# The two expert stages of a graph attention and mixture-of-experts kernel: a loop over eight tiles against stages written out tile by tile

## The chip, the cores and the metric

One core of one Trainium2 chip. The metric is the device time of one execution in microseconds (us); lower is better. The kernel has one launch and the core works alone, so there are no collectives and no other cores in the profile.

## What is computed

The reference has two layers with residual connections over x of shape (8, 1024, 128), that is 8192 tokens of 128 features:

```python
x = x + gnn(layernorm(x), adj, Wq, Wk, Wv, Wo, bo)          # 8 heads of 16, softmax over masked scores
x = x + ffn(layernorm(x), gate_w, gate_b, w1, w2, w3)

# ffn, for one token x:
probs = softmax(x @ gate_w + gate_b)                          # 16 experts
top_probs, top_idx = top_k(probs, 2); top_probs /= top_probs.sum()
hidden_e = silu(x @ w1[e]) * (x @ w2[e])                      # 128 -> 256
out = sum over the two chosen e of top_prob_e * (hidden_e @ w3[e])   # 256 -> 128
```

The change touches the second layer alone. There every token goes to two of the 16 experts.

## The kernel before, in words

The program runs its stages one after the other. Each stage is a block of five instruction streams (SP, PE, ACT, DVE, POOL), and each block ends with all engines meeting. The stages are `prepare` (layer norm, q, k, v), then for a first group of five graphs and a second group of three: `attention`, `combine` (output projection, second layer norm, gate logits) and `route`. `route` gives each token two rows, called slots, in a buffer in HBM that is sorted by expert and padded so that a tile of 128 slots belongs to one expert. The expert number of each tile stands in the SBUF tensor `grp.expert`. The group of five graphs has 96 slot tiles, the group of three has 64. After that come `experts` for group 0 (96 tiles), `experts` for group 1 (64 tiles), and `finish`, which adds the gathered expert rows to x and stores the output.

In `experts` a tile goes through these steps, named by the functions in the code:

- SP: `load` (L1022) brings the tile's rows from HBM into one of eight buffers `x_in`; `store` (L1027) writes the result `y` back. There are two buffers `y`.
- PE: `turn_x` (L1061) transposes the tile into the single buffer `x_ps`; `up` (L1068) multiplies with both first matrices of the tile's expert into `h_ps` (a 128x512 product in fp32, which runs as two matmuls, each with its own weight load); `turn_hidden` (L1077) makes two transposes into `t_ps`; `down` (L1087) multiplies with the third matrix into `y_ps` (four matmuls).
- ACT: `copy_x` (L1101) copies `x_ps` to `xT`, `gate_up` (L1108) makes the silu, `copy_hidden` (L1115) copies `t_ps` to `hT`.
- DVE: `multiply` (L1126) makes `hidden`, `copy_y` (L1134) copies `y_ps` to `y`.
- POOL does other work beside it: in the stage of group 0 it scatters the rows of group 1 to their slots (L963), in the stage of group 1 it gathers the results of group 0 (L982, 80 indirect DMAs). The 48 gathers of group 1 run in `finish`.

What sets the order of the work is the helper `staggered` (L593). At step i an engine handles tile i - lag in each of its functions. On PE a step is: `up` of tile i-1, `turn_x` of tile i, `down` of tile i-3, `turn_hidden` of tile i-2, in this order. `staggered` writes the first eight steps out, then makes a loop (`Fori`, L611) whose body holds eight steps, and writes the last steps out after it. In the loop the tile number is a register, so each wait on a semaphore compares with a value that the engine's sequencer works out first:

```python
with eng.Fori(peeled // unroll, count // unroll) as m:
    if before:
        before(unroll * m)
    for r in range(unroll):
        step(unroll * m + r, r, False)
```

PE has to know the expert of a tile to address its matrices. In the steps that are written out, `expert_of` (L1053) reads one number into a register before each `up` and each `down`. In the loop, `load_experts` (L1044) reads ten numbers at the head of each pass, by the argument `before`. There are 11 passes in group 0 and 7 in group 1. The four engines SP, PE, ACT and DVE each have their own loop of this form.

Of the kernel before, what the change touches and what calls it, by code (L numbers as in the profile page):

```python
# [17 lines left out]
E, HID = 16, 256  # L18
# [968 lines left out]
def experts(nc, t, grp, pool_work):  # L987
# [3 lines left out]
    KH = HID // P  # L991
    XRING = 8
    UP, DOWN = 1, 3
    slots = grp.slot_tiles
    ctx = ExitStack()
    with ctx:
# [21 lines left out]
        def _(sp):  # L1018
# [9 lines left out]

            staggered(sp, slots, ((0, load), (5, store)), XRING)
            for p in range(2):  # L1030
# [7 lines left out]
        def _(pe):  # L1038
            numbers = {}

            def load_experts(i):

                least = i - DOWN
                _, values = nc.values_load_multi_w_load_instructions(  # L1044
                    grp.expert[0:1, bass.ds(least, XRING + DOWN - UP)], engines=(mybir.EngineType.PE,),
                    min_val=0, max_val=E - 1,
                    skip_runtime_bounds_check_because="route() takes the least of its count and the last expert")
                numbers.clear()
                numbers.update({k - DOWN: value for k, value in enumerate(values)})

            def expert_of(n, r, stage):
                if isinstance(n, int):
                    return pe.value_load(grp.expert[0:1, n:n + 1], min_val=0, max_val=E - 1)  # L1053

                return numbers[(r + stage) % XRING - stage]

# [6 lines left out]
            def up(n, r, early):  # L1063
                p, e = r % 2, expert_of(n, r, UP)
                pe.wait_ge(xT_done, n + 1)
                if early > 1:
                    pe.wait_ge(hidden_done, n - 1)
                nc.tensor.matmul(h_ps[p][:, :], xT[p][:, :], t.w12[:, e, :], start=True, stop=True)\  # L1068
                    .then_inc(h_done, 1)
# [11 lines left out]
            def down(n, r, early):  # L1081
                p, e = r % 2, expert_of(n, r, DOWN)
                pe.wait_ge(hT_done, n + 1)
# [7 lines left out]
            pe.wait_ge(t.weights_loaded, 16 * (2 + KH))  # L1091
            staggered(pe, slots, ((UP, up), (0, turn_x), (DOWN, down), (2, turn_hidden)), XRING, load_experts)

        @block.scalar
        def _(act):
# [20 lines left out]

            staggered(act, slots, ((0, copy_x), (1, gate_up), (2, copy_hidden)), XRING)

        @block.vector
        def _(dve):  # L1120
# [14 lines left out]

            staggered(dve, slots, ((1, multiply), (3, copy_y)), XRING)

# [153 lines left out]
```

## Time and profile before

| | |
|---|---|
| median of three runs | 1925.46 us (1919.99 to 1925.63) |
| profiled execution: span from first to last instruction | 1924.2 us |
| own time of the profiled execution | not given apart from its span; the three timed runs lie from 4.2 us below the span to 1.4 us above it |
| stage `experts`, group 0, first transpose to last result copied | 1451.6 to 1676.1 us |
| stage `experts`, group 1, the same | 1680.5 to 1835.1 us |
| busy share over the span: PE, DVE, ACT, POOL | 77%, 53%, 43%, 33% |

The profile is one execution, recorded by the hardware. Its times are microseconds from the first instruction. PE are the matmuls, PEld the weight loads, PEldq the other instructions of PE's sequencer (register instructions, waits, branches), and ACTq, DVEq and SPq the same for the other engines. "Idle before" is the time in which an engine did nothing before an instruction, and the name behind the arrow is what ended it. "issue" means that nothing which the profile shows was waited for.

### The profile page before, as it was taken

The page shows a single profiled execution, that of the slowest core. Times are in us where ns is not written, and L with a number is a line of the kernel's source. Part 1 is how long each engine was busy: PE and PEld are TensorE (multiplying, and loading weights), DVE is VectorE, ACT ScalarE, POOL GpSimd, SP SyncE. Part 2 cuts the span into 40 slices and gives each one's busy share as a digit, 9 for nine tenths or more (in the row PEclk, how much of TensorE's full clock was granted, in tenths as well). Part 3 has the DMA queues.
Part 4 walks back from the last instruction along what each step waited for, and adds up shares of the span by engine and source line. Part 5 has one row for each costly group of instructions (what it writes and reads, how often), then busy time and mean ns, then how long its engine had stood idle before and what let it go on. Part 6 is the DMA issues. An engine that isn't in the chain of part 4 may idle for free. (4 is left out here: it accounts for less than half of the span.)

```text
span 1924.2 us, 35816 instructions
## 1 busy us (share of the span) xinstructions
PE 1488.9 (77%) x10472; PEld 779.3 (41%) x10473; DVE 1015.6 (53%) x2370; ACT 833.9 (43%) x1677; POOL 641.6 (33%) x506
## 2 busy tenths in 40 slices
PE   5524899999999999966068999999756888788810
PEld 3410344444444444456004444444443555455500
DVE  7615766766676667047377666763083222222252
ACT  4440355555555555721204555556413444343400
POOL 1335323232323330022067884210026300077066
PEclk9755799999999999986559999999868999998955
DMA  3688453805407210030583255101142212233132
GB/s 102 229 246 160 86 200 111 167 29 89 132 17 137 67 34 18 23 97 22 83 159 100 93 104 137 34 17 34 59 153 88 77 57 58 60 103 106 58 86 74
DMA packets 162942, 178.25 MB, mean 93 GB/s; under 512 B 14480, under 2 KB 117776, under 8 KB 162832
## 3 DMA queue, kind: packets, MB, share of 16 engines
q1 hardware_dynamic: 116752, 134.74, 27.6%
q10 hardware_dynamic: 37888, 25.17, 5.3%
q0 software_dynamic: 8192, 16.79, 3.0%
q8 instruction: 78, 1.28, 0.3%
q14 instruction: 32, 0.26, 0.0%
HBM read 113.74 MB, written 62.91 MB: 92 GB/s over the span
## 5 line engine op out<-in xcount | busy, mean ns | idle before, releaser
L517 DVE CUSTOM_DVE_ANT_0 dump<-s_ps,mask 128x1024 bf16<-128x1024 f32 x512 | 617.9, 1224 | 299.3 <-PE s_ps L423 194.6
L554 ACT ACTIVATE probs<-st_ps 128x512 f32<-128x512 f32 x1024 | 553.2, 598 | 497.2 <-PE st_ps L451 494.8
L423 PE MATMUL s_ps<-kpack,qpack 96*128 96x512 bf16 x1024 | 335.4, 412 | 114.0 <-DMA kpack<-parts_dram 91.0
L446 PE MATMUL st_ps<-qpack,kpack 120*128 120x512 bf16 x1024 | 395.2, 386 | 31.6 <-ACT probs L554 23.6
L451 PE MATMUL st_ps<-identb,mask 128*128 128x128 bf16 x4096 | 398.8, 219 | 0.0
L376 POOL TENSOR_SCALAR mask<-adj_in 128x1024 bf16<-128x1024 int32 x64 | 232.2, 3628 | 478.0 <-DVE rowmax L517 380.3
L451 PEld LDWEIGHTS st_ps<-identb,mask 128*128 128x128 bf16 x4096 | 318.1, 98 | 157.3 <-issue 4.4
L466 PE MATMUL pv_ps<-probs,vbuf 128*32 128x512 f32 x2048 | 270.3, 605 | 0.0
L1068 PE MATMUL h_ps<-w,xT 128*128 x320 | 192.7, 686 | 53.4 <-issue 49.2
L982 POOL DMA_INDIRECT y_rows<-ys_dram,slot x128 | 140.1, 1095 | 266.7 <-POOLq L50 168.5
L1126 DVE TENSOR_TENSOR hidden<-h_ps,silu 128x256 f32<-128x256 f32 x160 | 67.9, 425 | 281.5 <-ACT silu L1108 261.4
L446 PEld LDWEIGHTS st_ps<-qpack,kpack 120*128 120x128 bf16 x1024 | 98.9, 97 | 266.2 <-ACT probs L554 209.1
L423 PEld LDWEIGHTS s_ps<-kpack,qpack 96*128 96x128 bf16 x1024 | 76.3, 100 | 172.3 <-DMA kpack<-parts_dram 91.8
L963 POOL DMA_INDIRECT xs_dram<-xn,slot x128 | 123.0, 961 | 53.9 <-issue 36.9
L1101 ACT ACTIVATE xT<-x_ps 128x128 f32<-128x128 f32 x160 | 44.5, 278 | 220.1 <-PE x_ps L1061 220.1
L1087 PEld LDWEIGHTS y_ps<-w,hT 128*128 128x128 f32 x640 | 90.5, 204 | 53.9 <-issue 53.8
L1087 PE MATMUL y_ps<-w,hT 128*128 x640 | 105.2, 290 | 2.3 <-ACT hT L1115 2.2
L685 POOL TENSOR_TENSOR x<-x,bo_row 128x128 f32<-128x128 f32 (+1 forms) x64 | 27.0, 455 | 233.0 <-DMA gb_row<-in_L_ffn_gate_b_dram 233.0
L1068 PEld LDWEIGHTS h_ps<-w,xT 128*128 128x128 f32 x320 | 51.5, 202 | 85.0 <-issue 84.9
L466 PEld LDWEIGHTS pv_ps<-probs,vbuf 128*32 128x32 f32 x2048 | 40.3, 108 | 90.9 <-ACT probs L554 51.1
L382 POOL COPY mask<-mask 128x1024 bf16 (+1 forms) x64 | 63.7, 1039 | 39.7 <-PE st_ps L451 39.4
L773 DVE RECIPROCAL rsum<-a_ps 128x32 f32<-128x32 f32 x16 | 5.7, 353 | 129.0 <-PE a_ps L703 129.0
(117 smaller groups left out, 1176.0 us busy)
## 6 DMA issues: line engine op xcount, KB each, us to landing
adj_in<-in_adj_dram SPq DMA_DIRECT2D x64, 512.0 KB, 5.2
vbuf<-v_dram ACTq DMA_DIRECT2D x32, 512.0 KB, 4.3
parts_dram<-parts SPq DMA_DIRECT2D x8, 1536.0 KB, 6.1
qpack<-parts_dram SPq DMA_DIRECT2D x48, 256.0 KB, 9.4
kpack<-parts_dram SPq DMA_DIRECT2D x48, 256.0 KB, 19.9
x_in<-xs_dram SPq DMA_DIRECT2D x160, 64.0 KB, 1.8
ys_dram<-y SPq DMA_DIRECT2D x160, 64.0 KB, 1.6
v_dram<-vpad SPq DMA_DIRECT2D x8, 1024.0 KB, 8.2
```

The costliest lines, as they stand in the source:

```text
L376: nc.gpsimd.tensor_scalar(mask1[:, q, :], adj_in[:, q, :], 0.0, MASKED, ALU.is_le, ALU.mult)\
L423: last = nc.tensor.matmul(s1_ps[:, slot, kk * HALF:(kk + 1) * HALF], qpack[0:SROWS, b2, h, tile * P:(tile + 1) * P], kpack[0:SROWS, b2, h, ...
L446: nc.tensor.matmul(out, kpack[0:AROWS, b2, h, kt * P:(kt + 1) * P], qpack[0:AROWS, b2, h, hf * HALF:(hf + 1) * HALF], start=True, stop=Fal ...
L451: last = nc.tensor.matmul(st_ps[:, slot, qt * P:(qt + 1) * P], mask2[:, hf, qt, kt * P:(kt + 1) * P], t.identb[:, :], start=False, stop=(q ...
L466: last = nc.tensor.matmul(pv_ps[j * VW:(j + 1) * VW, :], vbuf[g][:, kt, j, :], probs[:, u % P_RING, :], start=(kt == 0), stop=(kt == TPB - 1))
L517: nc.vector.tensor_tensor_reduce(out=dump[:, u % 2, :], in0=s1_ps[:, slot, :], in1=mask1[:, qt, :], scale=1.0, scalar=-3e38, op0=ALU.add, ...
L554: nc.scalar.activation(probs[:, u % P_RING, :], st_ps[:, slot, :], ACT.Exp, scale=SCALE)\
L963: pool.indirect_dma_start(self.grp.xs_dram[:, :], bass.IndirectOffsetOnAxis(ap=self.t.slot[:, tile, j:j + 1], axis=0), self.t.xn2[:, tile, ...
L982: pool.indirect_dma_start(self.t.y[:, tile, j, :], None, self.grp.ys_dram[:, :], bass.IndirectOffsetOnAxis(ap=self.t.slot[:, tile, j:j + 1 ...
L1068: nc.tensor.matmul(h_ps[p][:, :], xT[p][:, :], t.w12[:, e, :], start=True, stop=True)\
L1087: last = nc.tensor.matmul(y_ps[p][:, :], hT[p][:, k * P:(k + 1) * P], t.w3[:, e, k, :], start=(k == 0), stop=(k == KH - 1))
L1126: nc.vector.tensor_tensor(hidden[p][:, :], h_ps[p][:, HID:], silu[p][:, :], ALU.mult)\
```

## The change

`experts` no longer calls `staggered`. SP, PE, ACT and DVE each get a plain Python loop over all steps of the stage, so the program holds every tile's instructions one after another, without branch. Tile numbers are constants, and so are the values that the waits compare with. On PE the expert numbers are read eight at a time, the first eight ahead of the stage's first step and the others at steps 4, 12, 20 and so on, each for the block of eight tiles that begins four steps later. `expert_of` and its reads of one number are gone. The number of multi-number reads is 1 + 11 in group 0 and 1 + 7 in group 1. All arithmetic, buffers, DMAs and the order of the functions within a step are as they were.

```diff
--- before.py
+++ after.py
@@ -990,6 +990,7 @@
     rows = lambda dram: dram.rearrange("(t p) d -> t p d", p=P)
     KH = HID // P
     XRING = 8
+    LOADED = 8
     UP, DOWN = 1, 3
     slots = grp.slot_tiles
     ctx = ExitStack()
@@ -1026,7 +1027,10 @@
                 sp.wait_ge(y_copied, n + 1)
                 sp.dma_start(rows(grp.ys_dram)[n], y[p][:, :]).then_inc(stored[p], 16)
 
-            staggered(sp, slots, ((0, load), (5, store)), XRING)
+            for i in range(slots + 5):
+                for lag, stage in ((0, load), (5, store)):
+                    if 0 <= i - lag < slots:
+                        stage(i - lag, (i - lag) % XRING, i - lag)
             for p in range(2):
                 sp.wait_ge(stored[p], 16 * (slots // 2))
 
@@ -1036,23 +1040,15 @@
 
         @block.tensor
         def _(pe):
-            numbers = {}
-
-            def load_experts(i):
-
-                least = i - DOWN
+            expert = {}
+
+            def load_experts(first):
+
                 _, values = nc.values_load_multi_w_load_instructions(
-                    grp.expert[0:1, bass.ds(least, XRING + DOWN - UP)], engines=(mybir.EngineType.PE,),
-                    min_val=0, max_val=E - 1,
+                    grp.expert[0:1, first:first + LOADED], engines=(mybir.EngineType.PE,), min_val=0, max_val=E - 1,
                     skip_runtime_bounds_check_because="route() takes the least of its count and the last expert")
-                numbers.clear()
-                numbers.update({k - DOWN: value for k, value in enumerate(values)})
-
-            def expert_of(n, r, stage):
-                if isinstance(n, int):
-                    return pe.value_load(grp.expert[0:1, n:n + 1], min_val=0, max_val=E - 1)
-
-                return numbers[(r + stage) % XRING - stage]
+                for k, value in enumerate(values):
+                    expert[first + k] = value
 
             def turn_x(n, r, early):
                 pe.wait_ge(x_loaded[r], 16 // XRING * (n - r) + 16)
@@ -1061,7 +1057,7 @@
                 nc.tensor.transpose(x_ps[:, :], x_in[r][:, :], t.ident[:, :]).then_inc(x_turned, 1)
 
             def up(n, r, early):
-                p, e = r % 2, expert_of(n, r, UP)
+                p, e = r % 2, expert[n]
                 pe.wait_ge(xT_done, n + 1)
                 if early > 1:
                     pe.wait_ge(hidden_done, n - 1)
@@ -1079,7 +1075,7 @@
                 last.then_inc(turned, 1)
 
             def down(n, r, early):
-                p, e = r % 2, expert_of(n, r, DOWN)
+                p, e = r % 2, expert[n]
                 pe.wait_ge(hT_done, n + 1)
                 if early > 1:
                     pe.wait_ge(y_copied, n - 1)
@@ -1089,7 +1085,13 @@
                 last.then_inc(y_done, 1)
 
             pe.wait_ge(t.weights_loaded, 16 * (2 + KH))
-            staggered(pe, slots, ((UP, up), (0, turn_x), (DOWN, down), (2, turn_hidden)), XRING, load_experts)
+            load_experts(0)
+            for i in range(slots + DOWN):
+                if i % LOADED == LOADED // 2 and i + LOADED // 2 < slots:
+                    load_experts(i + LOADED // 2)
+                for lag, stage in ((UP, up), (0, turn_x), (DOWN, down), (2, turn_hidden)):
+                    if 0 <= i - lag < slots:
+                        stage(i - lag, (i - lag) % XRING, i - lag)
 
         @block.scalar
         def _(act):
@@ -1114,7 +1116,10 @@
                     act.wait_ge(y_done, n - 1)
                 nc.scalar.activation(hT[p][:, :], t_ps[p][:, :], ACT.Copy).then_inc(hT_done, 1)
 
-            staggered(act, slots, ((0, copy_x), (1, gate_up), (2, copy_hidden)), XRING)
+            for i in range(slots + 2):
+                for lag, stage in ((0, copy_x), (1, gate_up), (2, copy_hidden)):
+                    if 0 <= i - lag < slots:
+                        stage(i - lag, (i - lag) % XRING, i - lag)
 
         @block.vector
         def _(dve):
@@ -1133,7 +1138,10 @@
                     dve.wait_ge(stored[p], 8 * (n - p))
                 nc.vector.tensor_copy(y[p][:, :], y_ps[p][:, :]).then_inc(y_copied, 1)
 
-            staggered(dve, slots, ((1, multiply), (3, copy_y)), XRING)
+            for i in range(slots + 3):
+                for lag, stage in ((1, multiply), (3, copy_y)):
+                    if 0 <= i - lag < slots:
+                        stage(i - lag, (i - lag) % XRING, i - lag)
 
 
 def finish(nc, t, groups, out, gathers):
```

The order of the instructions shows what the sequencers get. First PE, one tile of the loop, before (ISA and REGISTER_ALU rows are instructions of the sequencer alone; `h_ps` is the product of `up`, `x_ps` the transpose of `turn_x`):

```order
L1065 ISA
L1067 ISA
L1068 ISA
L1068 MATMUL h_ps_0<-w,xT_0 128x512
L1058 ISA
L1060 ISA
L1061 MATMUL x_ps<-ident,x_in_0 128x128
L1083 ISA
L1085 ISA
L1087 ISA
L1087 MATMUL y_ps_0<-w,hT_0 128x128
```

The same place in the changed kernel, to the end of the tile:

```order
L1064 ISA
L1064 MATMUL h_ps_0<-w,xT_0 128x512
L1057 MATMUL x_ps<-ident,x_in_0 128x128
L1083 ISA
L1083 MATMUL y_ps_0<-w,hT_0 128x128
L1083 ISA
L1083 MATMUL y_ps_0<-w,hT_0 128x128
L1073 MATMUL t_ps_0<-ident,hidden_0 128x128 x2
```

Of the rows for the sequencer only those that work out a matrix's address stay; those that work out a wait's value are gone. Next ACT, one tile of the loop, before:

```order
L1098 ISA
L1100 ISA
L1101 ACTIVATE xT_0<-x_ps 128x128
L1105 ISA
L1107 REGISTER_ALU
L1108 ACTIVATE silu_0<-h_ps_0 128x256
L1112 ISA
L1114 ISA
L1115 ACTIVATE hT_0<-t_ps_0 128x256
```

And in the changed kernel, two tiles:

```order
L1103 ACTIVATE xT_0<-x_ps 128x128
L1110 ACTIVATE silu_0<-h_ps_0 128x256
L1117 ACTIVATE hT_0<-t_ps_0 128x256
L1103 ACTIVATE xT_0<-x_ps 128x128
L1110 ACTIVATE silu_0<-h_ps_0 128x256
```

Nothing stands between the activations any more. Last PE where the expert numbers are read, before, at the head of the loop:

```order
L1077 MATMUL t_ps_0<-ident,hidden_0 128x128 x2
L611 UNCONDITIONAL_BRANCH
L611 ISA
L1044 TENSOR_LOAD expert
L1065 REGISTER_ALU
L1067 ISA
L1068 ISA
```

And in the changed kernel, at step 4:

```order
L1083 MATMUL y_ps_0<-w,hT_0 128x128
L1073 MATMUL t_ps_0<-ident,hidden_0 128x128 x2
L1047 TENSOR_LOAD expert
L1064 ISA
L1064 MATMUL h_ps_0<-w,xT_0 128x512
```

The read stands in the same place within a step as before, between `turn_hidden` and `up`, in the middle of a block of eight tiles instead of at its head. Over the whole program the order has 841 more rows on PE, 282 on ACT, 186 on DVE and 184 on SP.

## Rows read from the trace of the kernel before

**Rows 1.** The page: the chain that ended last, by line.
```profile
POOL y_rows L982 3%; DMA y_rows<-ys_dram,slot 0%; DVE x L1165 0%; POOLq L1145 0%; DVEq L1145 0%; PEldq L1145 0%
```
**Rows 2.** The waits from 1240 us on: who waited for whom, us, times, longest.
```profile
ACT xT L1101 <- PE x_ps L1061: 220.1, 160, 19.7
...
POOL y_rows L982 <- PEq L1145: 59.8, 1, 59.8
...
PE h_ps L1068 <- issue: 49.2, 24, 2.9
```
**Rows 3.** The timeline of PE where pass 1 of group 0 begins: start, us.
```profile
1467.91 0.27 PE L1061 MATMUL x_ps<-ident,x_in 128*128 128x128 f32 x1
...
1468.56 0.38 PE L1077 MATMUL t_ps<-ident,hidden 128*128 128x128 f32 x2
1471.41 1.12 PE L1068 MATMUL h_ps<-w,xT 128*128 x2 [2.47 <-issue]
1472.37 0.27 PE L1061 MATMUL x_ps<-ident,x_in 128*128 128x128 f32 x1
...
1473.28 1.12 PE L1068 MATMUL h_ps<-w,xT 128*128 x2
```
**Rows 4.** PE's reads of expert numbers, ten and one at a time: ns min/median/max.
```profile
L1053 PEldq TENSOR_LOAD <-expert x32: 296/302/502, 1451.6 to 1832.8; - x32
L1044 PEldq TENSOR_LOAD <-expert x18: 2430/2486/2740, 1468.6 to 1810.7; - x18
```
**Rows 5.** The loop's own instructions on PE: ns min/median/max.
```profile
L611 PEldq FUSED_REGOPS  x18: 68/68/73, 1468.4 to 1810.6; - x18
...
L611 PEldq COMPARE_BRANCH  x18: 76/208/231, 1486.8 to 1829.1; - x18
```
**Rows 6.** Passes of the loop, group 0, busy time by engine, and PEclk, the granted clock.
```profile
1471.41:1490.17 18.76, 15.45 (x73) 9.08 (x73) 5.07 (x16) 7.43 (x24) 14.19 (x16) 1.00 0.36 112
...
1546.24:1563.87 17.63, 14.98 (x73) 9.08 (x73) 4.99 (x16) 7.54 (x24) 0.00 (x0) 1.00 0.21 59
...
1619.19:1638.11 18.92, 16.27 (x73) 10.12 (x73) 4.98 (x16) 7.54 (x24) 0.00 (x0) 0.91 0.19 55
...
sum 184.37, PE 156.87 PEld 95.65 DVE 49.98 ACT 75.24 POOL 30.00; mean PE 15.69 PEld 9.57 DVE 5.00 ACT 7.52 POOL 3.00
```
**Rows 7.** The timeline of ACT in the loop, same stretch as rows 3.
```profile
1472.76 0.28 ACT L1101 ACTIVATE xT<-x_ps 128x128 f32<-128x128 f32 x1 [3.40 <-PE x_ps L1061]
```
**Rows 8.** The timeline of PE in steps written out, with single reads.
```profile
1454.42 0.42 PE L1061 MATMUL x_ps<-ident,x_in 128*128 128x128 f32 x1
1455.30 1.70 PE L1068 MATMUL h_ps<-w,xT 128*128 x2 [0.46 <-ACT xT L1101]
...
1459.21 0.27 PE L1061 MATMUL x_ps<-ident,x_in 128*128 128x128 f32 x1
...
1461.16 0.27 PE L1061 MATMUL x_ps<-ident,x_in 128*128 128x128 f32 x1
...
1463.48 0.27 PE L1061 MATMUL x_ps<-ident,x_in 128*128 128x128 f32 x1
```
**Rows 9.** The timeline of ACT, same stretch as rows 8.
```profile
1454.88 0.28 ACT L1101 ACTIVATE xT<-x_ps 128x128 f32<-128x128 f32 x1 [2.54 <-PE x_ps L1061]
...
1459.52 0.28 ACT L1101 ACTIVATE xT<-x_ps 128x128 f32<-128x128 f32 x1 [1.30 <-PE x_ps L1061]
```
**Rows 10.** Six passes of the loop, group 1, the same, summed.
```profile
sum 114.36, PE 98.50 PEld 60.78 DVE 29.85 ACT 45.23 POOL 60.36; mean PE 16.42 PEld 10.13 DVE 4.98 ACT 7.54 POOL 10.06
```
**Rows 11.** The page, DMA issues: the stores of y, us to landing.
```profile
ys_dram<-y SPq DMA_DIRECT2D x160, 64.0 KB, 1.6
```
**Rows 12.** The page: PE's instruction counts, and the queue of its instruction fetches.
```profile
PE 1488.9 (77%) x10472; PEld 779.3 (41%) x10473; DVE 1015.6 (53%) x2370; ACT 833.9 (43%) x1677; POOL 641.6 (33%) x506
...
q8 instruction: 78, 1.28, 0.3%
```
**Rows 13.** Waits of PE's weight loads in attention, 224 to 830 us.
```profile
PEld st_ps L446 <- issue: 11.5, 12, 4.1
```

## The prediction

> **What bounds the kernel now.** I read the chain that ended last first. It is short: behind the last gather on POOL stands the end of the expert stage of group 1, and the chain names little beyond L982 [rows 1]. So the question is what sets the length of the two expert stages. The waits of that part answer it. POOL's first gather in `finish` waits 59.8 us for PE, so the 80 gathers of the stage of group 1 are done long before it ends, and a shorter stage ends the kernel sooner by the same amount. PE idles 49.2 us ahead of `h_ps` on "issue", in 24 stretches of up to 2.9 us: it waits for its own sequencer, not for data. ACT waits 220.1 us for `x_ps`, so ACT has room [rows 2].
>
> The timeline shows both patterns [rows 3]. From the `x_ps` at 1472.37 back to the product at 1471.41 are 0.96 us and on to the next product at 1473.28 are 0.91 us, so one tile takes 1.87 us. Ahead of 1471.41 PE idles 2.47 us. In that hole lies the read of ten expert numbers: 2.49 us in the median, 18 times, against 0.30 us for one number [rows 4]. The read starts at 1468.6, when PE starts its last transposes at 1468.56 [rows 3, 4]. The loop's own instructions are small beside it: a branch of 0.21 us and a register instruction of 0.07 us [rows 5]. An undisturbed pass of eight tiles takes 17.63 us, so it has 17.63 - 8 x 1.87 = 2.7 us beyond its tiles [rows 6].
>
> **Term 1, the tile.** What runs round and sets 1.87 us is a ring of two engines: `x_ps` starts, ACT copies it, PE takes the copy for the next product, and 0.96 us after that comes the next `x_ps`. In the loop ACT's copy starts at 1472.76, 0.39 us after `x_ps`, and takes 0.28; it ends at 1473.04 and the product follows at 1473.28, 0.24 later [rows 3, 7]. The sum is 0.39 + 0.28 + 0.24 + 0.96 = 1.87. The steps that are written out at the head of the stage have constants in their waits, as the change has everywhere. There ACT's copy starts 0.31 us after `x_ps` (1459.21 to 1459.52), and a product whose sequencer was not held up by reads starts 0.14 us after the copy's end (1455.16 to 1455.30) [rows 8, 9]. The new ring is 0.31 + 0.28 + 0.14 + 0.96 = 1.69 us. It cannot shrink much more, since PE itself has 0.96 us from product to `x_ps`, and from `x_ps` to the start of the last transposes it was 0.65 (1467.91 to 1468.56), 1.61 in all before the second transpose [rows 3]. The bounds are 1.63 and 1.87; I take 1.69, since it is made of measured links. Eight tiles save 8 x 0.175 = 1.40 us.
>
> **Term 2, the read.** It is moved to the middle of a block, but it stays in PE's instruction stream between the transposes and the next product, so it is no more hidden than before. It reads eight numbers instead of ten. From 0.30 for one and 2.49 for ten, one number more costs 0.243 us and eight cost 2.00 [rows 4]. The sequencer needs about 0.3 us from the end of the read to the product: the read from 1468.6 to about 1471.1 is followed by the product at 1471.41 [rows 3, 4]. Before it, the read began 0.69 us after `x_ps` (1467.91), with the branch, its register instructions and two wait values ahead of it [rows 3, 5]. Without these it can begin about 0.5 us earlier, and PE works off what is queued in the meantime. So the product comes 0.15 + 2.00 + 0.3 = 2.45 us after `x_ps`, where it comes 0.73 after it in a tile without read: 1.7 us. The bounds are 1.4 (the read begins still earlier) and 2.3 (as late as now). I take 1.65. The excess of a pass falls from 2.7 to 1.65, and a block of eight saves 1.40 + 1.05 = 2.45 us. With 18 passes before and 18 reads after, besides the first ones, that is 44 us. The Trainium skill (Runtime: NRT & Kernel Launch, section on instruction fetch mechanics) states about 200 ns for each register that a TENSOR_LOAD reads, even in bulk. By that figure eight numbers would take 1.6 us and the term would grow by some 7 us; the rows here say 243 ns for each, and they decide.
>
> **Term 3, the written-out ends.** The steps with single reads take 1.95 and 2.32 us (1459.21, 1461.16, 1463.48) [rows 8] against 1.69. Some seven such steps at each head and the last three steps save an estimated 3 us for each stage, 6 us in all. The first read of eight numbers stands ahead of the first transpose. It is hidden by the first load of `x_in`, which needs nearly as long; I charge 0.3 us for each stage, which is 0.6.
>
> **Term 4, the clock.** TensorE's granted clock is 1.00 in some passes and about 0.91 in others, which means that part of such a pass ran at 1.2 instead of 2.4 GHz, and it is the passes with a mean below 1 that take around 18.9 us (for one: 18.92, beside 17.63) [rows 6]. Sixteen passes take 184.37 + 114.36 = 298.73 us, against 16 x 17.65 = 282.4 [rows 6, 10]. Of the 16.3 us between them 1.1 belong to the first pass, which has a clock of 1.00 and lost its time elsewhere [rows 6]. The other 15 us are the price of the low clock. What PE did before the clock fell was to idle 2.5 to 2.9 us at the read. After the change that idle time is 1.4 to 1.5 us (the product comes 2.4 us after `x_ps`, and the transposes end 1.03 after it). The trace has no such hole of that size inside a stage. I take it that all 15 us come back; the bounds are 0 and 15.
>
> **Sum.** 44 + 6 - 0.6 + 15 = 65 us. From the profile's span this is 1924.2 - 65 = 1859; the median of the runs stands 1.3 us above that span, so the forecast is **1860 us**.
>
> **What costs nothing.** SP, ACT and DVE lose register instructions and branches; they wait for PE in each step, so this counts only where ACT stands in the ring. The stores of `y` take 1.6 us to land and the two buffers give them two tiles, 3.4 us from now on, against 1.6 + 0.3 for the copy + about 0.2 to issue [rows 11]. If that cover is gone, DVE's copy and then `down` are late next. POOL's gathers have 59.8 us of room and lose about 27 of them.
>
> **The rivals.**
> (a) *The clock keeps falling at the reads.* For it: 1.4 us of idle time is still a hole in each block. Against it: about half of it is gone, and in five of ten passes of group 0 even the larger hole had no fall behind it. Then terms 1 to 3 stay: 1875 us.
> (b) *The tile does not get shorter.* The ring loses its links, but something else holds 1.87 us, for instance the stores' round trip beside the gathers, or PE's own 1.61 us and more. For it: the 1.69 is put together from steps that never ran undisturbed one after another. Then the blocks save 18 x 1.05 = 19 us, the ends 3, and the clock 0 to 15: between 1888 and 1903 us, 1895 in the middle.
> (c) *Slower: code that is fetched too late.* The loop's code stays in place, while the written-out code must come in all the way. PE's queue for it moved 1.28 MB in 78 packets, 16.4 KB each, for 10472 + 10473 = 20945 matmuls and weight loads [rows 12]. The stages have 18 of these and some four other instructions per tile, 3600 in all, about 14 packets. ACT, DVE and SP add 652 rows of the order, which I put at 5 packets more. The kernel gets slower if each of the 19 costs over 65 / 19 = 3.4 us. The longest idle time of PE's weight loads on issue in attention, where the code is long too, was 4.1 us [rows 13]; at that price it is 78 us lost and 1938 us. Against it: those 12 idle times sum to 11.5 us in 600 [rows 13]. The skill's same page and section says that crossing such a boundary is mostly hidden; by that rule (c) costs next to nothing, and the trace agrees so far as those 11.5 us go.
> (d) *No change within the measurement*: the read would have to cost as much for eight numbers as for ten, the ring not shrink and the clock stay. 1920 us.
>
> **How the numbers follow.** Forecast 0.61, (a) 0.18, (b) 0.15, (c) 0.03, (d) 0.03 (of it 0.01 faster by over 0.3%). Faster than 0.3%, which is about what a measurement of this kernel can tell from no change: 0.95; within 0.3%: 0.02; slower: 0.03. The forecast's own bounds are 1850 (the shorter ring, an earlier read) and 1870 (less of the clock comes back, a ring of 1.75). With (a) the range reaches to 1884; it leaves (b), (c) and (d) out, which are 0.21.
>
> **What would show it.** Right: the period of `x_ps` in a block is 1.69 us, ACT's copy starts 0.31 after it; 20 reads with a median of 2.00 us; PE idles about 1.4 us ahead of one product in eight; the granted clock stays 1.00 from the third tile of each stage on; the stages last about 188 and 126 us. Wrong: a period above 1.8 us, reads of 2.4 us, a clock of 0.9, idle time on issue at places other than the reads, or DVE's copy of `y` waiting for stores.

## The result, and the profile after

The changed kernel takes 1838.56 us in the median of four runs (1836.69 to 1842.52), and the kernel before 1925.1, also in the median of four. The ratio is 0.9553, with a 95% interval of 0.9523 to 0.9583. The gain of 86.5 us is larger than the 65 forecast, and the time lies below the range of 1850 to 1884. The profiled execution has a span of 1837.6 us.

The waits of PE during the two stages come first (engine, tile, line, what was waited for: us in total, times, longest). They answer to the "issue" row of [rows 2]:

```profile
PE x_ps L1057 <- DMA x_in<-xs_dram: 20.0, 4, 14.0
PE y_ps L1083 <- ACT hT L1117: 2.2, 4, 0.6
PE h_ps L1064 <- ACT xT L1103: 2.1, 5, 0.5
PE h_ps L1064 <- issue: 0.6, 3, 0.3
```

The 49.2 us on issue have become 0.6 (the two stages alone are shown here). Most of the 20.0 us for `x_in` are the first loads of the stages, 14.0 us for the longest of them. The reads themselves (ns min/median/max) answer to [rows 4]:

```profile
L1047 PEldq TENSOR_LOAD <-expert x20: 587/592/776, 1454.2 to 1723.8; - x20
```

Eight numbers take 0.592 us, where the sum had charged 2.00. The timeline of PE around one read (start, us, line, operation) answers to [rows 3]:

```profile
1477.05 0.27 PE L1057 MATMUL x_ps<-ident,x_in 128*128 128x128 f32 x1
...
1478.02 1.12 PE L1064 MATMUL h_ps<-w,xT 128*128 x2
1478.98 0.27 PE L1057 MATMUL x_ps<-ident,x_in 128*128 128x128 f32 x1
...
1479.75 1.07 PE L1064 MATMUL h_ps<-w,xT 128*128 x2
1480.66 0.27 PE L1057 MATMUL x_ps<-ident,x_in 128*128 128x128 f32 x1
...
1481.43 1.07 PE L1064 MATMUL h_ps<-w,xT 128*128 x2
1482.34 0.27 PE L1057 MATMUL x_ps<-ident,x_in 128*128 128x128 f32 x1
```

and ACT's, same stretch, to [rows 7] and [rows 9]:

```profile
1477.36 0.28 ACT L1103 ACTIVATE xT<-x_ps 128x128 f32<-128x128 f32 x1 [0.63 <-PE x_ps L1057]
...
1479.29 0.28 ACT L1103 ACTIVATE xT<-x_ps 128x128 f32<-128x128 f32 x1 [0.88 <-PE x_ps L1057]
...
1480.97 0.28 ACT L1103 ACTIVATE xT<-x_ps 128x128 f32<-128x128 f32 x1 [0.63 <-PE x_ps L1057]
```

A tile without read takes 1.68 us (1478.98 to 1480.66, and on to 1482.34). Its links are 0.31 us from `x_ps` to ACT's copy, 0.28 for the copy, 0.18 to the product at 1479.75 and 0.91 to the next `x_ps`. The one step in eight that holds the read takes 1.93 us (1477.05 to 1478.98): the product comes 0.97 us after `x_ps` in place of 0.77, and 0.96 lie behind it in place of 0.91. A block of eight therefore takes 13.7 us where nothing disturbs it (up to 14.3 elsewhere), where a pass took 17.63 [rows 6]. The inner parts of both stages, as busy us by engine (PE, PEld, DVE, ACT, POOL), granted clock, DMA share and GB/s, answer to [rows 6] and [rows 10]:

```profile
1460.00:1625.00 165.00, 163.53 (x850) 107.02 (x849) 59.68 (x190) 89.83 (x286) 42.11 (x44) 1.00 0.32 92
1640.00:1745.00 105.00, 104.12 (x549) 68.86 (x547) 37.40 (x121) 56.61 (x182) 68.75 (x73) 1.00 0.44 121
```

The granted clock is 1.00 in both, the higher of its two levels (2.4 GHz). PE is busy 99% of the time. Only the start of a stage is slow: from 1456 to 1460 us, after PE has waited 14.0 us for the first load, the granted clock is 0.50, and the first two tiles take 2.8 and 2.7 us (2.85 and 2.42 before). In some of the runs below (e5, e7, v3) four tiles are slow there, so about 2 us of a difference between two profiles can come from it.

The page's rows on the two instruction queues (packets, MB, share) and its chain answer to [rows 12] and [rows 1]:

```profile
q8 instruction: 90, 1.47, 0.3%
q14 instruction: 43, 0.35, 0.1%
...
POOL y_rows L982 3%; DMA y_rows<-ys_dram,slot 0%; DVE x L1173 0%; POOLq L1153 0%; DVEq L1153 0%; PEldq L1153 0%
```

Before, the second of these queues had:

```profile
q14 instruction: 32, 0.26, 0.0%
```

The written-out code came in with 12 more packets on the one queue and 11 more, of half the size, on the other, and no idle time of PE on issue in the stages is longer than 0.3 us. The chain still ends as before: `finish` is reached sooner and takes about what it took.

**Where the 86.5 us came from.** From first transpose to last copied result the stages took 224.5 and 154.6 us and now take 171.8 (1455.9 to 1627.7) and 116.8 (1633.1 to 1749.9), which is 90.5 less. The stages begin 4.3 us later than in the profile of before; the stages ahead of them are the same code, and over the profiles of this study their end varies by as much (the first read begins between 1450.5 and 1455.5 us). With 1.0 us more between the two stages and 1.4 us less behind the second, this gives the 86.6 us between the two spans.

| part | forecast | measured | how |
|---|---|---|---|
| tile | 25 | 26 | 144 tiles x (1.866 - 1.683) |
| read | 19 | 44 | 18 blocks x (2.7 - 0.25) |
| clock | 15 | 15 | no fall in the stages |
| ends | 6 | about 5 | what is left of the 90.5, net of steps that now wait for `x_in` |

### The profile page after: what moved, and what is told of

Read it like the earlier page. It is cut to its first block and busy times, and to the rows that moved or that the text cites. A ratio compares the mean times of both kernels' runs of the same rounds, so it can differ in the third digit from the quotient of the medians.

```text
span 1837.6 us, 33389 instructions
## 1 busy us (share of the span) xinstructions
PE 1448.9 (79%) x10472; PEld 765.9 (42%) x10472; DVE 1016.7 (55%) x2370; ACT 833.0 (45%) x1677; POOL 640.4 (35%) x506
## 5 line engine op out<-in xcount | busy, mean ns | idle before, releaser
L1064 PE MATMUL h_ps<-w,xT 128*128 x320 | 176.0, 632 | 3.5 <-ACT xT L1103 2.1
L1083 PEld LDWEIGHTS y_ps<-w,hT 128*128 128x128 f32 x640 | 84.2, 191 | 46.4 <-issue 45.9
L1083 PE MATMUL y_ps<-w,hT 128*128 x640 | 98.7, 277 | 2.2 <-ACT hT L1117 2.2
L536 DVE COPY qpack<-s_ps 24x4096 bf16 (+1 forms) x16 | 36.8, 2297 | 64.2 <-PE s_ps L433 64.2
```

The source lines that it names most:

```text
L1083: last = nc.tensor.matmul(y_ps[p][:, :], hT[p][:, k * P:(k + 1) * P], t.w3[:, e, k, :], start=(k == 0), stop=(k == KH - 1))
```

## The experiments

Each edit is to the changed kernel unless it says otherwise. "Block" is the time of eight tiles from `x_ps` to `x_ps`. Each kernel ran two to four times (e9 once), and each ratio is to runs of the kernel before that were made beside it, whose medians lie between 1922.6 and 1926.1 us. So the ratios compare two rows of different groups better than the medians do.

| kernel | median us | ratio to before, 95% |
|---|---|---|
| changed | 1838.56 | 0.9523 to 0.9583 |
| e1: ten numbers, as the loop read them | 1891.51 | 0.9782 to 0.9882 |
| e2: ten numbers from a multiple of eight | 1846.34 | 0.9547 to 0.9647 |
| e3: eight numbers from 8k + 5 | 1861.39 | 0.9625 to 0.9725 |
| e4: before's loop, two reads of eight | 1893.13 | 0.979 to 0.989 |
| e5: ACT in its loop again | 1845.14 | 0.9551 to 0.9606 |
| e6: read at the head of the block | 1836.53 | 0.9503 to 0.9573 |
| e7: first reads alone | 1834.84 | 0.9496 to 0.9563 |
| e8: DVE and SP in their loops again | 1843.25 | 0.9539 to 0.9606 |
| e9: reads of many shapes | 1842.2 (one run) | no interval |
| e10: before's loop, `turn_x` first | 1917.63 | 0.9935 to 0.9989 |
| v1: `turn_x` first | 1837.72 | 0.9517 to 0.9554 |
| v2: v1, read behind `up` | 1840.43 | 0.9538 to 0.9575 |
| v3: store two steps later | 1835.72 | 0.9492 to 0.9553 |
| v4: v2 and v3 together | **1820.52** | 0.9416 to 0.9482 |

### What a read costs: e1, e2, e3

The shortfall of the sum is in the read, so the first question was why ten numbers took 2.49 us and eight take 0.59. The loop's reads began at tile number 8m - 3, the new ones begin at a multiple of eight. e1 reads ten from 8k + 5, e2 ten from 8k, e3 eight from 8k + 5 (with the starts moved, e1 and e3 have 11 later reads in group 0 and 7 in group 1 as before, and one short read more in each). The lines that differ, without those for the length:

```diff
-                    load_experts(i + LOADED // 2)
+                    load_experts(i + 1, LOADED + 2)               # e1
+                    load_experts(i + LOADED // 2, LOADED + 2)     # e2
+                    load_experts(i + 1)                           # e3
```

> Question of the first four runs: why does a read of eight expert numbers take 0.59 us where I expected 2.00? The changed kernel differs from the kernel before in three things: the address is a constant and not a register, it starts at a multiple of eight numbers (32 bytes), and it is eight numbers, not ten. This run: written out as the change has it, but each read takes ten numbers from 8k+5, as the loop did, at a constant address. Theory A (count or start decides): the reads take about 2.4 us, a pass gets 1.8 us longer, the kernel some 33 us slower than the changed one, about 1872 us, and the granted clock begins to fall at the reads again. Theory B (the register in the address decides): reads stay at about 0.65 us and the kernel at 1839 to 1841 us.

> As the run with ten numbers from 8k+5, but the ten start at a multiple of eight, 8k. If the count (more than eight) decides: reads of about 2.4 us, about 1872 us. If the start decides: about 0.65 us for each read and 1839 to 1841 us. If the register in the address decides: the same 0.65 us.

> Written out, eight numbers for each read, but from 8k+5 and not from 8k. If the start (a 32-byte border inside the read) decides: reads of 2.0 us or, if the read is cut at the border, twice a fast read, about 1.0 us; the kernel 1850 to 1865 us. If the count or the register decides: 0.59 us and 1839 us.

The reads in e1, then e2, then e3 (ns min/median/max, first and last start):

```profile
L1047 PEldq TENSOR_LOAD <-expert x22: 595/2461/2688, 1451.6 to 1789.6; - x22
```

```profile
L1047 PEldq TENSOR_LOAD <-expert x20: 593/1080/1335, 1451.7 to 1729.7; - x20
```

```profile
L1047 PEldq TENSOR_LOAD <-expert x22: 597/1946/2054, 1453.8 to 1759.9; - x22
```

The same ten numbers cost 2.46 us or 1.08, by where they begin, and eight cost 1.95 or 0.59. So the price per number that the sum used, 0.243 us, is right for a read from 8k + 5 (ten minus eight: 0.26 each) and wrong for one from 8k. Neither forecast for e2 came true as it stood: the start decides most of the price, but the ten take 1.08 us and not 0.65, and the kernel 1846 us and not 1839 to 1841; e9 below has the reason. In e3 the step with the read takes 3.3 to 3.5 us (once 3.75) and an undisturbed block 15.06; with reads of about 2.0 us the kernel lands at 1861, within 2 us of the forecast of 1860. e1 shows the clock as well. Its busy rows, beside those of e3 (columns as above):

```profile
1460.00:1610.00 150.00, 132.49 (x640) 87.67 (x639) 44.18 (x142) 66.11 (x213) 40.05 (x42) 0.92 0.28 81
1670.00:1725.00 55.00, 47.34 (x230) 30.68 (x228) 15.98 (x51) 24.25 (x78) 41.59 (x45) 0.93 0.41 111
```

```profile
1460.00:1610.00 150.00, 136.01 (x708) 89.21 (x707) 49.25 (x157) 74.51 (x239) 41.66 (x44) 1.00 0.30 88
1670.00:1725.00 55.00, 49.64 (x262) 33.12 (x263) 17.50 (x58) 26.81 (x86) 41.59 (x45) 1.00 0.46 122
```

and the waits of PE in e1:

```profile
PE h_ps L1064 <- issue: 34.8, 19, 2.2
```

e1 has the changed kernel's constants in all its waits, and the clock is at 0.92 again, with idle stretches of up to 2.2 us at the reads. A block with a fall takes 17.1 to 17.5 us there, one without 15.6 to 15.8. In e3 the clock stays at 1.00. From e1 down to e3 are 30 us; 0.5 us for each of 18 reads are 9 of them, and the other 21 go with the falls: 14 blocks by 1.5 us. They are also why e1 takes 1891 us where 1872 were forecast: that forecast had the reads right and named the falls, but gave them no price.

### Address in a register, or where it begins: e4

Ten from 8m - 3 in the loop had a register in the address too. e4 keeps before's loop and replaces the read by two reads of eight from 8m - 8 and 8m, addressed by a register:

```diff
-                    grp.expert[0:1, bass.ds(least, XRING + DOWN - UP)], ...
+                for back in (XRING, 0):
+                        grp.expert[0:1, bass.ds(i - back, XRING)], ...
```

> The kernel before with its loop, but the read of ten numbers from 8k+5 is replaced by two reads of eight from 8k-8 and 8k, both at an address in a register. If the register decides: each takes 2.0 us, a pass gets 1.5 us longer, 1950 us. If the count or the start decides: each takes 0.6 us, 1.2 in all against 2.49; a pass gets 1.3 us shorter, and the granted clock falls less often: 1925 - 18 x 1.3 = 1902 us, and down to 1887 us if all 15 us of the clock come back.

```profile
L1045 PEldq TENSOR_LOAD <-expert x36: 586/609/726, 1469.5 to 1780.7; - x36
```

A read with a register in its address takes 0.609 us, nearly the 0.592 of one without, so the register is not what made the old read slow. Passes go from 17.63 to about 16.6 us (tile still 1.87) and the clock is nearly whole, with one fall:

```profile
1460.00:1610.00 150.00, 134.25 (x639) 81.20 (x637) 43.70 (x140) 66.35 (x212) 39.28 (x41) 0.99 0.26 79
1670.00:1725.00 55.00, 49.38 (x238) 29.79 (x237) 15.96 (x51) 24.91 (x80) 41.59 (x45) 1.00 0.41 111
```

The time, 1893 us, lies within the 1887 to 1902 forecast. So a third of the gain, 30 us, is to be had in the loop by reads that begin at a multiple of eight alone.

### What a read costs, by shape: e9

My theory by then was that groups of eight are read at once. The rival was a smaller group, 16 bytes or four numbers. e9 reads each tile's number once, in pieces of sixteen shapes, each on a line of its own:

```diff
-                if i % LOADED == LOADED // 2 and i + LOADED // 2 < slots:
-                    load_experts(i + LOADED // 2)
+                if i == 5 and slots > 8:
+                    expert.update(zip(range(8, 12), ...values_load...(grp.expert[0:1, 8:12], **many)[1]))
+                elif i == 9 and slots > 12:
...
```

> The changed kernel with its reads cut in other ways, each on a line of its own, so that each shape has its price: 8-11, 12-19, 20-23, 24-25, 26-33, 34, 35-39, 40-55, 56-62, 63, 64-72, 73-79, 80-87, 88-91, 92-93, 94-95 (numbers of the tiles from which and to which a read goes). Theory: a read is fast only for whole groups of eight that start at a multiple of eight, 0.59 us for the first group; all else costs 0.30 us for the first number and 0.243 for each further one: four from 8 about 1.0 us, eight from 12 about 2.0, eight from 26 about 2.0, nine from 64 about 0.84, sixteen from 40 about 0.9. Rival (the fast way is a span of 16 or 32 bytes wherever it starts at a multiple of its size): four from 8 and four from 20 about 0.45 us, eight from 12 about 0.9.

In order, the rows are four numbers from 8, eight from 12, two from 24, eight from 26, five from 35, sixteen from 40, seven from 56, one from 63, and seven from 73:

```profile
L1093 PEldq TENSOR_LOAD <-expert x2: 333/340/348, 1461.1 to 1642.0; - x2
L1095 PEldq TENSOR_LOAD <-expert x2: 588/648/709, 1468.0 to 1648.8; - x2
...
L1099 PEldq TENSOR_LOAD <-expert x2: 545/547/549, 1488.6 to 1669.5; - x2
L1101 PEldq TENSOR_LOAD <-expert x2: 2032/2052/2072, 1492.2 to 1673.1; - x2
...
L1105 PEldq TENSOR_LOAD <-expert x2: 1295/1318/1341, 1509.1 to 1690.1; - x2
L1107 PEldq TENSOR_LOAD <-expert x2: 1116/1119/1122, 1518.5 to 1699.4; - x2
L1109 PEldq TENSOR_LOAD <-expert x2: 1082/1120/1157, 1546.2 to 1727.4; - x2
L1111 PEldq TENSOR_LOAD <-expert x2: 304/306/307, 1559.2 to 1739.9; - x2
...
L1115 PEldq TENSOR_LOAD <-expert x1: 1820/1820/1820, 1576.7 to 1576.7; - x1
```

The rival's rule won, at lower prices than it named: eight from 12, a start that is a multiple of four and not of eight, take 0.65 us (0.9 forecast), and four from 20 take 0.336 (0.45). Each shape ran once or twice. From a start that is a multiple of four numbers, the first four cost 0.34 us and each further four about 0.26 (sixteen: 0.34 + 3 x 0.26 = 1.12). What is left over costs 0.24 to 0.26 us for each number (seven from 56: 0.34 for four, 0.78 for the other three; e2's ten: 0.59 and two by 0.24). A read that starts elsewhere pays the price of single numbers all the way, even where whole groups lie inside it: eight from 26 take 2.05 us, and seven from 73 take 1.82.

The Trainium skill (Runtime: NRT & Kernel Launch, section on instruction fetch mechanics) gives about 200 ns for each register of a TENSOR_LOAD even in bulk. It speaks of loads from HBM; these are from SBUF. Only the starts off a multiple of four come near its figure (243 to 260 ns for each number); sixteen numbers in 1.119 us are 70 ns each. The Trainium skill (DMA: Bandwidth & Descriptors, section on latency and other measured facts) states a floor of about 600 ns for a `tensor_load`, without saying from which memory; one number here took 0.306 us.

### Is reading ahead worth anything: e6, e7

e6 reads at the head of the block that needs the numbers. e7 does only the first read of a stage and takes `expert[n % 8]` in every block, so it computes with the matrices of other experts than the reference does:

```diff
-                if i % LOADED == LOADED // 2 and i + LOADED // 2 < slots:
-                    load_experts(i + LOADED // 2)
+                if i % LOADED == 0 and 0 < i < slots:             # e6; in e7 nothing
+                    load_experts(i)
```

> The changed kernel with each read at the first step of the block that it is for (steps 8, 16, ...) instead of four steps ahead. Theory: reading ahead gives nothing, since the read stands in PE's stream either way; an excess of 0.25 us for each read and 1839 us, as the changed kernel. Rival (reading ahead hides the read): the reads cost 0.6 us or more each, 6 us or more in all, 1845 us.

> The changed kernel without the 18 reads after the first one of each stage; a tile n uses the matrices of expert number n mod 8, so the numbers that are computed are others and the work is the same. It measures what the reads still cost. By the periods of the changed kernel a step with a read takes 1.93 to 1.97 us against 1.68: 18 x 0.27 = 5 us less, 1834 us. Rival (the reads also cost the tiles near them, or nothing): below 1830 or 1839 us.

e6 is at 1836.53 us and the changed kernel at 1838.56, with overlapping intervals, and its steps with a read take 1.91 to 2.31 us, where the changed kernel's take 1.91 to 2.35; in both most are below 2.0. So reading half a block ahead gives nothing that can be measured: the read stands in PE's stream wherever it is put. e7 has undisturbed blocks of 13.47 us, 8 x 1.683, where the changed kernel has 13.7: the reads still cost 18 x 0.25 = 4.5 us. Its time, 1834.84 us, is the one forecast, though the intervals overlap here too.

### The tile: e5, e8, e10

e5 gives ACT its loop back, e8 gives DVE and SP theirs:

```diff
-            for i in range(slots + 2):
-                for lag, stage in ((0, copy_x), (1, gate_up), (2, copy_hidden)):
...
+            staggered(act, slots, ((0, copy_x), (1, gate_up), (2, copy_hidden)), XRING)
```

> The changed kernel with ACT alone back in the loop over eight tiles. Theory: the tile's time is set by a ring of PE and ACT, and ACT's copy starts 0.39 us after x_ps in the loop against 0.31 written out, so a tile takes 1.68 + 0.08 = 1.76 us and the kernel about 144 x 0.08 = 11 us more, 1850 us. Rival (only PE's sequencer counts, ACT has 138 us of idle time): 1.68 us and 1839 us.

> The changed kernel with DVE and SP back in their loops, PE and ACT written out. Theory: neither stands in the ring that sets the tile's time, so 1.68 us for a tile and 1839 us, within 4 us. Rival (each engine's waits on constants bring a part): 1845 us or more.

PE's transposes in e5, and ACT's copies in the same stretch:

```profile
1525.10 0.27 PE L1057 MATMUL x_ps<-ident,x_in 128*128 128x128 f32 x1
...
1526.86 0.27 PE L1057 MATMUL x_ps<-ident,x_in 128*128 128x128 f32 x1
...
1528.63 0.27 PE L1057 MATMUL x_ps<-ident,x_in 128*128 128x128 f32 x1
```

```profile
1525.49 0.28 ACT L1103 ACTIVATE xT<-x_ps 128x128 f32<-128x128 f32 x1 [0.79 <-PE x_ps L1057]
...
1527.25 0.28 ACT L1103 ACTIVATE xT<-x_ps 128x128 f32<-128x128 f32 x1 [0.72 <-PE x_ps L1057]
```

ACT's copy starts 0.39 us after `x_ps`, as in [rows 3, 7], and the tile takes 1.765. So 0.08 of the 0.183 us come from ACT's waits on constants, one to one, as a link of the ring must. The other 0.10 are PE's: from the end of ACT's copy to the next `x_ps` it is 1.19 us before (1473.04 [rows 7] to the `x_ps` at 1474.23), and 1.09 in e5 (1525.77 to 1526.86) as in the changed kernel. In time e5 lost 6.6 us, where 11 were expected; the intervals overlap, so the period of the tile is the firmer reading. In e8 the undisturbed tile stays 1.68: DVE and SP are not in the ring. It is 4.7 us slower, just outside the 4 us forecast, again with intervals that overlap. Its profile gives a part of the reason: 8 transposes wait for `x_in` instead of 4, 22.1 us in all instead of 20.0.

e10 asks whether the ring can be broken in the loop instead. It puts `turn_x` ahead of `up`, so that the copy by ACT runs beside a product:

```diff
-            staggered(pe, slots, ((UP, up), (0, turn_x), (DOWN, down), (2, turn_hidden)), XRING, load_experts)
+            staggered(pe, slots, ((0, turn_x), (UP, up), (DOWN, down), (2, turn_hidden)), XRING, load_experts)
```

> The kernel before, with its loop, its slow read and its waits on registers; on PE turn_x of tile i stands ahead of up of tile i-1 in each step, so ACT's copy has a whole tile's time and the ring of PE and ACT is broken. Theory of the ring: the tile gets shorter although all register instructions stay, from 1.87 to 1.65-1.70 us, 18 x 8 x 0.18 = 26 us less, about 1899 us. Rival (PE's sequencer sets the time by its number of instructions): 1.85 us or more, 1920 us or more.

It missed: 1917.63 us, 8 us below the kernel before where 26 were forecast. PE's transposes in it:

```profile
1495.05 0.27 PE L1061 MATMUL x_ps<-ident,x_in 128*128 128x128 f32 x1
...
1496.72 0.27 PE L1061 MATMUL x_ps<-ident,x_in 128*128 128x128 f32 x1
...
1498.58 0.32 PE L1061 MATMUL x_ps<-ident,x_in 128*128 128x128 f32 x1
...
1500.55 0.27 PE L1061 MATMUL x_ps<-ident,x_in 128*128 128x128 f32 x1
...
1502.22 0.27 PE L1061 MATMUL x_ps<-ident,x_in 128*128 128x128 f32 x1
```

Steps of 1.67, 1.86 and 1.97 us follow each other; over the undisturbed passes a tile takes 1.82 in the mean. So the ring was worth 0.05 us a tile in the loop. With the ring gone, something else holds the loop's tile there. The register instructions ahead of each wait on PE are the likely holder, since the same order without them gives 1.63 (v1); no run took them away alone, so this stays an inference.

### A version that beats both: v1 to v4

With constants in the waits, PE's own work is what is left: 1.61 us were counted in the prediction. v1 breaks the ring, v2 also puts the read behind `up`, where PE has two products queued (the first two lines go in v2 alone):

```diff
-                if i % LOADED == LOADED // 2 and i + LOADED // 2 < slots:
-                    load_experts(i + LOADED // 2)
-                for lag, stage in ((UP, up), (0, turn_x), (DOWN, down), (2, turn_hidden)):
+                for lag, stage in ((0, turn_x), (UP, up), (DOWN, down), (2, turn_hidden)):      # v1
                     if 0 <= i - lag < slots:
                         stage(i - lag, (i - lag) % XRING, i - lag)
+                    if stage is up and i % LOADED == LOADED // 2 and i + LOADED // 2 < slots:   # v2
+                        load_experts(i + LOADED // 2)
```

> The changed kernel with turn_x of tile i ahead of up of tile i-1. If the ring sets 1.68 us, breaking it leaves PE's own work, about 1.63 us for a tile (two products 0.43 each, seven passes of 0.11): 160 x 0.05 = 8 us less, about 1830 us. The read may cost more, since PE has no slack for it: up to 3 us back. Rival (PE's own work already sets the time): 1838 us.

> As the run with turn_x first, and the reads stand right behind up, where two long matmuls are queued, instead of ahead of turn_x. If PE then covers the 0.59 us of a read: 18 x 0.25 = 4.5 us less than with turn_x first alone, about 1826 us. Rival (the read delays what is behind it by as much): the same time as that run.

Both missed (1837.72 and 1840.43, no gain), and the profile of v1 says why. Three of its transposes, and its wait for `x_in`:

```profile
1499.65 0.27 PE L1057 MATMUL x_ps<-ident,x_in 128*128 128x128 f32 x1
...
1501.28 0.27 PE L1057 MATMUL x_ps<-ident,x_in 128*128 128x128 f32 x1
...
1503.81 0.33 PE L1057 MATMUL x_ps<-ident,x_in 128*128 128x128 f32 x1 [0.73 <-DMA x_in<-xs_dram]
```

```profile
PE x_ps L1057 <- DMA x_in<-xs_dram: 26.6, 14, 14.1
```

The tile is 1.63 us, but one step is 2.53: the transpose comes earlier in the step, and now the load of its tile is late. PE waits 14 times, 26.6 us against 4 times and 20.0 in the changed kernel (v2: 15 times, 30.1 us). The reads cost more in v1 as well: two steps of 1.85 us follow each other there, 0.42 us for a read in place of 0.25. SP issues loads and stores in one stream, and ahead of the next load stands a store that waits for the copied `y` of a tile five back. So loads go out only 2.3 us ahead of their transpose in v1 (3.1 in the changed kernel), and one takes 2.0 us in the median to land and up to 3.5. Most steps are in time so; a load that is held up is not. Ahead of the step of 2.53 us one issue took 1.62 us on SP, where 0.43 is usual:

```profile
1500.61 1.62 SPq L1023 DMA_DIRECT2D x_in<-xs_dram  x1
```

What holds up such an issue no run shows; the changed kernel and v4 have some too. v3 lets the store wait two steps longer, on the changed kernel, and v4 does so on v2:

```diff
-            for i in range(slots + 5):
-                for lag, stage in ((0, load), (5, store)):
+            for i in range(slots + 7):
+                for lag, stage in ((0, load), (7, store)):
```

> The changed kernel with SP's store of tile i-7 instead of i-5 in step i, so that the load of the next tile leaves about 6.5 us ahead of its transpose, not 3.1. Theory: the waits of PE for x_in inside the stages go away, and with them the stray steps of 1.8 to 2.1 us, about 4 us in all: 1835 us. Rival (the stray steps have another cause, such as ACT or the stores): 1838 us and the steps remain.

> turn_x first, the read behind up, and the store two steps later. Theory: the tile stays at 1.63 us without the waits for x_in: 18 us less than the changed kernel by the sum of the periods (10.6 us in group 0, 7.7 in group 1), about 1821 us. Rival (loads are late because the DMA queues are full, not because they leave late): 1836 us or more, with the waits for x_in still there.

v3 takes 1835.72 us. The time alone can't tell that from the rival's 1838, since the intervals overlap, but the trace can: PE waits for `x_in` 2 times, at the starts of the stages, and behind these every step takes 1.68 or 1.69 us, and 1.91 to 1.99 with a read. v4 hit: it takes 1820.52 us (1815.92 to 1823.77), a ratio of 0.9449 to before with an interval that lies wholly below that of the changed kernel. v4's stages and its wait for `x_in`:

```profile
1460.00:1610.00 150.00, 150.00 (x829) 105.72 (x828) 57.33 (x184) 86.19 (x276) 40.22 (x42) 1.00 0.34 99
1670.00:1725.00 55.00, 55.00 (x304) 38.61 (x303) 21.14 (x68) 31.45 (x101) 36.84 (x40) 1.00 0.47 126
```

```profile
PE x_ps L1057 <- DMA x_in<-xs_dram: 18.9, 2, 14.0
```

PE shows no idle time at all in 150 us. A block is 13.06 us, 8 x 1.63, and the read of 0.590 us costs nothing in it: now it is hidden. Neither v2 nor v3 alone is clear of the changed kernel; together they give 18 us. `turn_x` first with the later store, but with the read where it was, was not run, so how the 18 us divide among the three edits is read from the blocks alone. What bounds the stages from here is PE's own work: six matmuls and three transposes for each tile.

## Why the prediction was right and wrong

- **What bounds the kernel** held. The gain of the stages reached the end (90.5 us less in the stages, less the 4.3 by which they began later), and POOL's gathers did not come into the way: their first gather in `finish` waited 59.8 us for PE before [rows 2] and still waits 22.8 us.
- **Term 1, the tile**, held: 1.68 us against 1.69. The links 0.31 and 0.28 came out as read in the written-out head of the stage. The third and fourth were 0.18 and 0.91 instead of 0.14 and 0.96; what counts is their sum, 1.09 against 1.10. The floor below it held too: v4's tile takes 1.63.
- **Term 2 failed, at the step "one number more costs 0.243 us and eight cost 2.00".** It drew a line through two rows, one number and ten [rows 4], and took the slope for the cost of any read. Both rows were true, but the read of ten began at 8m - 3, and e1 to e3 and e9 show that the start decides: 0.59 us for these eight. The rest of the term held. It put the product at 0.15 + read + 0.3 us after `x_ps`; with 0.59 that is 1.04, and 0.97 was measured; with e3's 1.95 it is 2.40, and e3's step of 3.3 to 3.5 less 0.96 is about that. The saving on reads came to 44 us in place of 19. These 25 us are more than the miss of 21.4; against them stands above all the later start of the stages in this profile, 4.3 us, which no term could hold. The bounds of 1.4 and 2.3 were wrong with it, since both were built on the 2.00; no bound stood for the price itself.
- **"It is no more hidden than before"** held for this placing: e6 is equal, e7 shows 0.25 us still paid. It is not true for every placing, as v4 shows.
- **Term 3** held about (5 against 6), as a remainder and not as a measurement. **Term 4** held: the clock no longer falls, and with it all 15 us came back. The forecast had rested on idle stretches of 1.4 us; at the reads they became shorter still, 0.3 us at most. e3, with stretches near the ones forecast, has a clock of 1.00 too, so the forecast would have held at its own price. Rival (a) falls with it.
- **Rival (b)**, the tile stays, fell at 1.68 us; e10 shows that in the loop something beside the ring holds a tile at about 1.82 us; written out, it is gone. **Rival (c)**, late code, fell: 23 more packets came on the two queues where 19 were counted, and PE was idle on issue for 0.6 us in all. The Trainium skill (Runtime: NRT & Kernel Launch, section on instruction fetch mechanics) says that crossing such a boundary is mostly hidden, and this agrees. **Rival (d)** fell.
- **What costs nothing**: right for the stores' round trip, for which DVE's copy of `y` waited 1.3 us in all; perhaps wrong by up to 5 us for SP and DVE, with whose loops more transposes wait for loads (e8), though the times don't settle it.

## What to carry to other kernels

A slope through two rows is a price only for operations of the same form: before extrapolating, list what else differs between them (start, length, address), and give that difference a bound of its own. Read numbers into registers in groups of four from a multiple of four, and behind work that is queued on the engine. Where two engines hand work round in a ring, what delays a link is paid for in each tile, as the 0.08 us of ACT's waits on registers here. Once the ring is gone, look for the next late transfer before judging the edit: changes that each give little alone can give 18 us together.

## What was not expected of the hardware

- A read into registers costs 0.34 us for four numbers and 1.12 for sixteen from a multiple of four, and 2.05 for eight from 26 (e9).
- A register in the address of such a read costs next to nothing: 0.609 us in the loop (e4), 0.592 with a constant.
- The clock falls with the idle time at the reads, but not in a simple way. With idle stretches of 1.9 to 2.2 us at the reads inside the blocks (e1) it is at 0.92 to 0.93, and 14 of 16 such stretches were followed by a fall. With stretches of up to 1.7 us (e3) it is at 1.00. e4, with reads of 0.6 us in pairs, had one fall, and that behind its longest stretch, 1.8 us. But in the kernel before, stretches of 2.6 us were followed by a fall in some passes and not in others. What decides, these runs leave open.
- A tile of 1.63 us with PE busy for 150.00 of 150 us (v4) was within reach of the same arithmetic.
